# Routing of a four-layer kernel: row statistics and router weights moved to the stage before, four banks of logits, another order of two roots

**Trace summary.** How to read it: one execution, slowest core, us unless ns; L and a number is a source line. 1 busy time by engine, 2 the same in 40 slices (tenths; PEclk the granted TensorE clock), 3 DMA queues, 4 the chain that set the end, 5 groups by cost and what they waited for, 6 DMA issues and landing times. The chain is left out here.

```text
span 1444.9 us, 33019 instructions
## 1 busy us (share of the span) xinstructions
PE 1159.9 (80%) x10541; PEld 892.3 (62%) x10553; DVE 921.6 (64%) x2868; ACT 727.8 (50%) x1440; POOL 591.3 (41%) x654
## 2 busy tenths in 40 slices
PE   6999768999279758999554797539998499984998
PEld 3666558999146647999532454529998266661333
DVE  5666475656367585656664478675665589754774
ACT  4666344666045234666334655505664256644775
POOL 4221124443573214444376188315442777311000
PEclk9999857999689857999867999559999689996999
DMA  4231011222244222223466242202222412100000
GB/s 118 60 93 59 2 59 52 70 69 64 70 147 165 76 58 52 69 69 68 95 128 122 42 127 76 59 6 69 69 69 68 125 49 62 33 9 0 19 20 23
DMA packets 107590, 97.15 MB, mean 67 GB/s; under 512 B 28497, under 2 KB 89298, under 8 KB 107282
## 3 DMA queue, kind: packets, MB, share of 16 engines
q1 hardware_dynamic: 89106, 56.59, 14.6%
q0 software_dynamic: 13472, 27.37, 8.5%
q10 hardware_dynamic: 4896, 11.70, 2.3%
HBM read 68.07 MB, written 23.86 MB: 64 GB/s over the span
## 5 line engine op out<-in xcount | busy, mean ns | idle before, releaser
L1061 POOL DMA_INDIRECT L_ffn_e_xin<-normed_rows,L_ffn_row_token x224 | 211.2, 943 | 274.6 <-PE L_ffn_e_p_x L1129 188.7
L1098 DVE TENSOR_TENSOR L_ffn_e_hT<-L_ffn_e_p_h,L_ffn_w_b 128x512 f32<-128x512 f32 x224 | 154.9, 692 | 144.9 <-PE L_ffn_e_p_h L1123 144.6
L1123 PE MATMUL L_ffn_e_p_h<-L_ffn_e_xT,L_ffn_e_w 128*128 128x128 f32 x1792 | 243.1, 280 | 0.0
L1135 PE MATMUL L_ffn_e_p_y<-L_ffn_w_w,L_ffn_e_hT 128*128 x1792 | 236.1, 275 | 0.0
L1123 PEld LDWEIGHTS L_ffn_e_p_h<-L_ffn_e_xT,L_ffn_e_w 128*128 128x128 f32 x1792 | 224.5, 197 | 0.3 <-issue 0.3
L1085 ACT ACTIVATE L_ffn_e_hT<-L_ffn_e_hT 128x512 f32<-128x512 f32 x224 | 141.2, 630 | 162.1 <-DVE L_ffn_e_hT L1098 157.3
L1135 PEld LDWEIGHTS L_ffn_e_p_y<-L_ffn_w_w,L_ffn_e_hT 128*128 128x128 f32 x1792 | 217.5, 192 | 0.1
L1081 ACT ACTIVATE L_ffn_e_w<-L_ffn_w_w 128x512 f32 x224 | 137.3, 617 | 88.1 <-PEq L87 76.3
L168 POOL DMA_INDIRECT L_xattn_rows<-expert_rows,slot_back x128 | 128.7, 1006 | 59.1 <-issue 35.0
L435 DVE TENSOR_REDUCE L_xattn_mx<-L_xattn_p_s 128x16 f32<-128x1024 f32 x64 | 78.3, 1223 | 70.6 <-PE L_xattn_p_s L529 70.4
L308 POOL TENSOR_TENSOR residual<-residual,L_xattn_ysb 128x128 f32<-128x128 f32 x64 | 29.2, 456 | 168.8 <-ACT L_xattn_ysb L340 168.7
(11 more groups left out here) (345 smaller groups left out, 2092.6 us busy)
## 6 DMA issues: line engine op xcount, KB each, us to landing
expert_rows<-L_ffn_e_y SPq DMA_DIRECT2D x224, 64.0 KB, 1.6
L_xattn_cT<-in_ctxT_dram SPq DMA_DIRECT2D x32, 256.0 KB, 3.2
L_ffn_w_w<-in_L_ffn_w_dram SPq DMA_DIRECT2D x14, 512.0 KB, 4.4
normed_rows<-L_ffn_r_xn SPq DMA_DIRECT2D x24, 256.0 KB, 2.3
L_ffn_w_w<-in_L_ffn_w_dram ACTq DMA_DIRECT2D x8, 768.0 KB, 5.1
L_xattn_c<-in_ctx_dram SPq DMA_DIRECT2D x16, 256.0 KB, 5.4
L_xattn_Km<-L_xattn_KT SPq DMA_DIRECT2D x251, 16.0 KB
L_ffn_e_xin<-normed_rows,L_ffn_row_token POOLq DMA_INDIRECT x224
```

The costliest lines, as they stand in the source:

```text
L1061: nc.gpsimd.indirect_dma_start(out=xin[:, i % D, :], out_offset=None, in_=kit.normed[:, :], in_offset=bass.IndirectOffsetOnAxis(ap=r.row_t ...
L1098: nc.vector.tensor_tensor(hT[s][:, :, :], p_h[s % 2][:, :].rearrange("p (k t) -> p k t", t=P), kit.B1[:, bass.ds(expert[u + 2], 1), :].squ ...
L1123: ins = nc.tensor.matmul(p_h[s % 2][:, k * P:(k + 1) * P], w1[s][:, k * P:(k + 1) * P], xT[:, s, :], start=True, stop=True)
L1135: ins = nc.tensor.matmul(p_y[s % 2][:, 0:C], hT[(s + 2) % D][:, k, :], kit.W2[:, bass.ds(expert[u], 1), k, :].squeeze(1), start=(k == 0), ...
```

**Timings so far.**

- time, median of 3 runs: 1447.96 us (1446.9 to 1449.72)
- the profiled execution's own time: 1446.74 us
- span of the profile: 1444.9 us
- busy: TensorE, VectorE, ScalarE, GpSimd: 1159.9, 921.6, 727.8, 591.3 us
- the first routing stage, 173 to 202 us: TensorE busy: 20.90 of 29.00 us
- the first routing stage, 173 to 202 us: VectorE busy: 21.21 of 29.00 us

**Computes.**

```python
x = x + L0_xattn(_layernorm(x), ctx, ctx, ...)
x = x + L0_ffn(_layernorm(x), ...)          # and so on: L1, L2, L3

def _layernorm(x, axis=-1, eps=1e-05):
    m = jnp.mean(x, axis=axis, keepdims=True)
    v = jnp.var(x, axis=axis, keepdims=True)
    return (x - m) / jnp.sqrt(v + eps)

def L0_ffn(x, router_w, expert_w1, expert_b1, expert_w2, expert_b2):
    router_logits = jnp.einsum('bnc,ec->bne', x, router_w)
    router_probs = jax.nn.softmax(router_logits, axis=-1)
    expert_weights, expert_idx = jax.lax.top_k(router_probs, TOP_K)   # TOP_K = 2
    ...
```

**Patch.**

1. `kit` gets the router weights and the statistics of the rows (`row_stats`). The router arrays are loaded with the last part of the expert weights, in the mixing stage.
2. The mixing stages take `bn_stats` of each tile as soon as its new rows are there. Routing begins with `bn_aggr`.
3. The logits pass through four banks (two of them shared with later uses), rows are turned two groups ahead of their logits with three buffers, and ScalarE writes the normalised rows in smaller pieces, partly behind the last turn.
4. In the last mixing stage the roots of the first two groups stand at other places in GpSimd's order (-9 becomes -8, -2 becomes -4), and the bias is added two steps later.

```diff
             if g == 0:
-                return dict(added=(-10, -9), spread=-8, rooted=GT - FETCH, centred=-6, ...)
+                return dict(added=(-10, -9), spread=-8, rooted=-8 if results else -9, centred=-6, ...)
             if results and g == 1:
-                return dict(added=(-2, -1), spread=-1, rooted=-2, centred=0, ...)
+                return dict(added=(-2, -1), spread=-1, rooted=-4, centred=0, ...)
...
-                if (g := group_at(n, 3)) is not None:
+                if (g := group_at(n, 1 if results else 3)) is not None:
                     add_bias(g)
...
+            def spread_of(j):                       # mha, VectorE
+                v.wait_ge(y_added, j + 1)
+                nc.vector.bn_stats(kit.row_stats[:, j, :], X[:, j, :])
...
+                if inputs and tile(n - 4):
+                    spread_of(n - 4)
+            if inputs:
+                spread_of(TILES - 1)
...
+        R = MOES[tag].routed                        # load_experts, last part
+        engine.dma_start(kit.router_w[:, 0:R], A[f"{tag}_router_w"]).then_inc(kit.experts_in, 16)
+        engine.dma_start(kit.router_b[:, 0:R], A[f"{tag}_router_b"]...).then_inc(kit.experts_in, 16)
+        kit.experts_loaded += 64
...
-        @block.sync                                 # route
-            sp.dma_start(wr[:, :], A[f"{tag}_router_w"]).then_inc(weights, 16)
-            sp.dma_start(br[:, :], A[f"{tag}_router_b"]...).then_inc(weights, 16)
...
         @block.scalar
-            for g in range(NG + 3):
...
-                if g >= 3:
-                    act.wait_ge(shift_ready, (g - 3) * GT // PART + 1)
-                    for t in range((g - 3) * GT, (g - 2) * GT):
-                        ins = nc.scalar.activation(xn[:, t, :], X[:, t, :], ACT.Identity, ...)
+            for g in range(NG):
+                act.wait_ge(xT_ps, g + 1)
+                if g >= 3:
+                    act.wait_ge(logits_ps, g - 2)
+                nc.scalar.activation(xT[g % 3][:, :], p_x[g % 2][:, :], ACT.Copy).then_inc(xT_ready, 1)
...
+                if g >= 2:
+                    normalised(2 * (g - 2), 2)
+            normalised(2 * (NG - 2), T - 2 * (NG - 2))
...
         @block.tensor
-                if g >= 1:
-                    t = (g - 1) % 2
-                    pe.wait_ge(xT_ready, g)
-                    if g >= 3:
-                        pe.wait_ge(lg_read, g - 2)
+                if g >= 2:
+                    done = g - 2
+                    pe.wait_ge(xT_ready, done + 1)
+                    if done >= BANKS:
+                        pe.wait_ge(lg_read, done - BANKS + 1)
...
         @block.vector
             for q in range(PARTS):
                 for t in range(q * PART, (q + 1) * PART):
-                    ins = nc.vector.bn_stats(stats[:, t, :], X[:, t, :])
-                c.done(ins)
-                if q >= 1:
-                    center(q - 1)
-                c.sync()
-                for t in range(q * PART, (q + 1) * PART):
                     ins = nc.vector.bn_aggr(mv[:, t, :], stats[:, t, :])
                 c.step(ins)
                 ts(var[:, part(q)], mv[:, part(q), 1], LN_EPS, None, ALU.add).then_inc(var_ready, 1)
+            center(0)
             for g in range(NG):
+                if g in (1, 2, 4):
+                    center((1, 2, 4).index(g) + 1)
                 v.wait_ge(logits_ps, g + 1)
...
                     tt(xg, xg, p_y[:, :]...).then_inc(y_added, 1)        # attention, VectorE
+                    v.wait_ge(y_added, m + 2)
+                    kit.passed(v)
+                    for j in range(GT):
+                        t = bass.ds(m * GT + j, 1)
+                        nc.vector.bn_stats(kit.row_stats[:, t, :].squeeze(1), X[:, t, :].squeeze(1))
...
+            def spread_of(k):                       # mlstm, VectorE
+                v.wait_ge(y_added, k + 1 if k < NP - 2 else NP)
+                for j in range(2 * k, 2 * k + 2):
+                    nc.vector.bn_stats(kit.row_stats[:, j, :], X[:, j, :])
...
                     add_y((n - 7) // 2)
+                    spread_of((n - 7) // 2)
...
+            spread_of(NP - 1)
```

More of the change, by code:

```diff
@@ L56, in __init__ @@
         self.experts_loaded = 0
+        self.router_w, self.router_b = sb("router_w", [C, 16]), sb("router_b", [P, 16])
+        self.row_stats = sb("row_stats", [P, TILES, 6])
         self.normed = nc.dram_tensor("normed_rows", (TOK, C), FP32, kind="Internal").ap()
@@ L231, in rows_at @@
             if g == 0:
-                return dict(added=(-10, -9), spread=-8, rooted=GT - FETCH, centred=-6, scaled=(-5, -5), turned=-4, asked=-3)
+                return dict(added=(-10, -9), spread=-8, rooted=-8 if results else -9, centred=-6, scaled=(-5, -5), turned=-4, asked=-3)
             if results and g == 1:
-                return dict(added=(-2, -1), spread=-1, rooted=-2, centred=0, scaled=(0, 0), turned=at - 3, asked=at - 2)
+                return dict(added=(-2, -1), spread=-1, rooted=-4, centred=0, scaled=(0, 0), turned=at - 3, asked=at - 2)
             if results and g == 2:
@@ L659, in load_experts @@
         engine.dma_start(kit.B2[:, 0:E, :], A[f"{tag}_b2"].unsqueeze(0).to_broadcast([P, E, C])).then_inc(kit.experts_in, 16)
-        kit.experts_loaded += 32
+        R = MOES[tag].routed
+        engine.dma_start(kit.router_w[:, 0:R], A[f"{tag}_router_w"]).then_inc(kit.experts_in, 16)
+        engine.dma_start(kit.router_b[:, 0:R], A[f"{tag}_router_b"].rearrange("(a c) -> a c", a=1).to_broadcast([P, R])).then_inc(kit.experts_in, 16)
+        kit.experts_loaded += 64
 def moe(kit, tag):
@@ L700, in route @@
         iota, ident = kit.iota, kit.ident
-        wr, br, wsum = sb("wr", [C, R]), sb("br", [P, R]), sb("wsum", [P, R])
-        stats, mv = sb("stats", [P, T, 6]), sb("mv", [P, T, 2])
+        wr, br, wsum = kit.router_w, kit.router_b[:, 0:R], sb("wsum", [P, R])
+        weights = (kit.experts_in, kit.experts_loaded)
+        stats, mv = kit.row_stats, sb("mv", [P, T, 2])
         var, rstd, shift = sb("var", [P, T]), sb("rstd", [P, T]), sb("shift", [P, T])
         half_powers = sb("half_powers", [P, 2 * GT])
-        xn, xT = sb("xn", [P, T, C]), [sb(f"xT{i}", [C, GROUP]) for i in range(2)]
+        xn, xT = sb("xn", [P, T, C]), [sb(f"xT{i}", [C, GROUP]) for i in range(3)]
         offset = sb("offset", [P, T, R])
@@ L717, in route @@
         at_row, at_tile, token_at = ([sb(f"{n}{i}", [P, w, Q], F16) for i in range(2)] for n, w in (("at_row", P), ("at_tile", m.tiles), ("token_at", m.tiles)))
-        p_x, p_l = [ps(f"p_x{i}", [P, GROUP]) for i in range(2)], [ps(f"p_l{i}", [P, 512]) for i in range(2)]
+        p_x = [ps(f"p_x{i}", [P, GROUP]) for i in range(2)]
         p_w, p_not, p_tot, p_rows = (ps(n, [P, 512]) for n in ("p_w", "p_not", "p_tot", "p_rows"))
-        weights, wsum_ps, wsum_ready, halves_set, dve, var_ready, rstd_ready, shift_ready, spread, offset_ready = (
-            sem(n) for n in "weights wsum_ps wsum_ready halves_set dve var_ready rstd_ready shift_ready spread offset_ready".split())
+        p_l = [ps(f"p_l{i}", [P, 512]) for i in range(2)] + [p_rows, p_not]
+        wsum_ps, wsum_ready, halves_set, dve, var_ready, rstd_ready, shift_ready, spread, offset_ready = (
+            sem(n) for n in "wsum_ps wsum_ready halves_set dve var_ready rstd_ready shift_ready spread offset_ready".split())
         xn_ready, xT_ps, xT_ready, logits_ps, lg_read, lg_ready, topped, kept, blank = (
@@ L729, in route @@
         PARTS = T // PART
+        BANKS, WIDE = len(p_l), R
         ROUNDS = 1 if not m.fallback else E
@@ L736, in _ @@
         def _(sp):
-            sp.dma_start(wr[:, :], A[f"{tag}_router_w"]).then_inc(weights, 16)
-            sp.dma_start(br[:, :], A[f"{tag}_router_b"].rearrange("(a c) -> a c", a=1).to_broadcast([P, R])).then_inc(weights, 16)
             for g in range(NG):
@@ L753, in _ @@
                 if q == 0:
-                    pool.wait_ge(weights, 32)
+                    pool.wait_ge(*weights)
                     pool.wait_ge(wsum_ready, 1)
@@ L758, in _ @@
                 pool.wait_ge(spread, q + 1)
-                tt(offset[:, part(q), :], offset[:, part(q), :], br[:, :].unsqueeze(1).to_broadcast(some), ALU.add).then_inc(offset_ready, 1)
+                tt(offset[:, part(q), :], offset[:, part(q), :], br.unsqueeze(1).to_broadcast(some), ALU.add).then_inc(offset_ready, 1)
             nc.gpsimd.memset(restart[:, :, 1:T], 1.0).then_inc(blank, 1)
@@ L773, in _, with normalised @@
         def _(act):
-            for g in range(NG + 3):
-                if g == 1:
+            def normalised(first, count):
+                for t in range(first, first + count):
+                    act.wait_ge(shift_ready, t // PART + 1)
+                    ins = nc.scalar.activation(xn[:, t, :], X[:, t, :], ACT.Identity, bias=shift[:, t:t + 1], scale=rstd[:, t:t + 1])
+                    if t % GT == GT - 1:
+                        ins.then_inc(xn_ready, 1)
```

(33 more changed lines are left out.)

**After the run.** The kernel now needs 1.4% less time.

The changed kernel took 1427.02 us (median of 4 executions, 1418.85 to 1434.59) against 1447.43 us of the kernel before; the ratio is 0.986, 95% interval 0.9827 to 0.9894. The executions of the changed kernel lie 16 us apart, those of the kernel before 5 us (thirteen others of it, in the experiments, 8.6 us). The profiled execution is the longest of the four, 1434.59 us with a span of 1432.5 us; three more profiled executions (last experiment) took 1432.32, 1430.96 and 1434.82 us. The median of all seven is 1430.96 us, which lies inside the forecast range.

What follows compares the result with a forecast made beforehand. The prediction took TensorE, busy at a granted clock of 0.50, as the bound of routing. Its terms summed as 1447.96 - 10.7 + 2.3 - 4.8 = 1434.8 us, range 1428 to 1442 us.

Steps and rivals of the forecast that it cites:

- its two stops: In each routing stage TensorE waits 1.88 us for router weights and 1.69 us for a logits bank; both delay the end.
- the routing term: In the three routing stages, removing TensorE's waits saves 3.57 us each, 10.7 us in all.
- the second stop: In routing, TensorE waits 1.69 us until VectorE has read one of two logits banks; the change removes this.
- the mixing loops have room: In the second layer's attention, statistics of 0.87 us and a 0.16 us wait fit 1.31 us idle; other loops likewise.
- The prediction's rival: Mixing loops are bound by VectorE; 96 statistics add 30 us against 15.5 gained, giving 1462 us; chance of slower 0.04.
- The forecast's 2.3 us: Statistics of the last rows stay in the open, about 0.3, 1.0 and 1.0 us, adding 2.3 us.
- the roots of the last mixing stage: In the last mixing stage, an earlier root on GpSimd removes most of VectorE's 5.22 us wait, saving 4.8 us.
- a rise of TensorE's clock: In routing, TensorE's unbroken run might raise its clock, saving another 10 us; no separate chance given.

**Why the prediction was right in its direction and too small.**

**Main cause: TensorE's stops in routing are gone.** All of the profiled gain lies there: the three routing stages together took 80.52 us before and 66.38 us after, 14.1 us less, while everything else took 1.8 us more (span 1444.9 to 1432.5 us). The prediction said that TensorE, running at a granted clock of 0.50 of full speed, is the bound of routing, and that its two stops, for the router arrays and for a free bank of logits, delay the end. That was right: with only the router arrays loaded in the stage again, TensorE waits for them 1.86 us in the first stage, the three stages take 2.2, 3.7 and 2.2 us more than in the changed kernel, and the kernel takes 1439.5 us. The stop for the bank was never put back alone; before, it ended with VectorE's reading of the first logits, and in the changed kernel no row shows it.

**The step that failed: the size of the routing term.** The forecast took the first stage's 1.88 + 1.69 = 3.57 us for each of the three and had 10.7 us; measured were 4.16, 5.82 and 4.16 us, 14.1 in all. The stops of the other two stages stand in the kernel before, those of the second, with 16 experts, longer:

```profile
496.13 0.61 PE L798 MATMUL L_ffn_r_p_w<-L_ffn_r_wr,ones 128*128 128x16 f32 x2 [3.00 <-DMA L_ffn_r_br<-in_L_ffn_router_b_dram]
...
504.58 1.86 PE L811 MATMUL L_ffn_r_p_l<-L_ffn_r_wr,L_ffn_r_xT 128*128 128x16 f32 x8 [2.00 <-DVE L_ffn_logits L860]
...
911.13 0.60 PE L798 MATMUL L_ffn_r_p_w<-L_ffn_r_wr,ones 128*128 128x8 f32 x2 [1.85 <-DMA L_ffn_r_br<-in_L_ffn_router_b_dram]
...
919.28 1.85 PE L811 MATMUL L_ffn_r_p_l<-L_ffn_r_wr,L_ffn_r_xT 128*128 128x8 f32 x8 [1.70 <-DVE L_ffn_logits L860]
```

All six stops add up to 12.1 us. The other 2.1 us are busy time of TensorE, 62.26 us before and 60.20 after over the three stages. The longer opening of the change is not their cause: with the rows turned only one group ahead of their logits TensorE was busy for 60.05 us. With the wait for the router arrays back it was busy for 20.67 us in the first stage, against 20.30 without it and 20.90 before; the matmuls behind that wait take 0.59 us, and 0.44 without it. So a stop cost more than its idle time: there 2.22 us for a wait of 1.86.

**Half wrong: why the second stop went.** The prediction named the early statistics and the four banks together. With all 96 statistics back in routing the first stage still took 22.30 us, to the hundredth what it took without them, and the kernel 1430.9 us, whose interval overlaps that of the change. Four banks let TensorE run on while VectorE is late, and VectorE, at 1.2 us a group against 2.45, catches up. So behind four banks the moved statistics bought nothing that shows at a clock of 0.50. They count when the clock is up: in the second stage of the same run, which stood at 0.63, TensorE waited 2.50 us for VectorE in spite of the four banks, was busy for 16.55 us, and the stage took 22.40 us with VectorE busy for 20.72 of them. The moved statistics with two banks were not run. In the changed kernel VectorE waits for each group's logits in the first stage (1.49, 1.27, 1.15 us for the first three), so there two banks would have been free in time; that is argued, not shown.

**Right in the main: the mixing loops have room.** The prediction's rival, loops bound by VectorE and 30 us more there, did not come: the mixing stages took 688.4 us before and 689.9 after. In the second layer's attention VectorE's idle time per group shrank from 1.31 to 0.29 us, as the 0.87 us and the wait of 0.16 us filled it. The forecast's 2.3 us for the last rows of three layers was too much: in the second layer the last statistics delay routing by 1.0 us, as forecast, but in the third layer VectorE still waited 4.87 us for the next stage behind its last statistics (5.78 before), and in the first routing begins 1.5 us behind the last addition in both kernels.

**Wrong: the roots of the last mixing stage.** The prediction counted 4.8 of the 5.22 us that VectorE had waited for a root. The wait did go, and the third of 32 tiles came 5.67 us earlier; but the fourth was only 2.64 us ahead and the last 1.01, since the next groups waited for gathered rows (1.32 us) and for the next root (1.40 us), which GpSimd still issues in order. With the reorder alone the kernel took 0.9988 of the time before, interval 0.9971 to 1.0005. And with the reorder left out of the change the last tile stood 1.31 us ahead of before as well. In nine profiles with the new order the last tile came 169.6 to 173.6 us behind the stage's first gather, in two with the old order 172.4 and 173.7: what is left of the gain does not stand out from this scatter.

**Wrong: that the clock stays at 0.50 in routing.** The prediction weighed a rise of TensorE's clock and dismissed it, because TensorE had been busy for 6.00 of 6.00 us at 0.50 before. In the changed kernel routing opens with three groups of turns (transposes on TensorE) in a row, and with the same routing code a first stage took 22.30 us at 0.50, 19.18 us at 0.59 and 16.46 us at 0.71, with 1.00 over 4 us in the middle of the last. Whether this opening is what lets the clock rise is not shown: four of six profiles with it had no rise in the first stage, and neither had the one profile with the rows turned one group ahead. The Trainium skill, "TensorE: Matmul & The Clock Gate", Part 1 on the HAM clock gate, says that the chip judges activity in a window that runs free of the kernel, so that the point of the rise differs from run to run. The traces agree only in part: executions differ (22.30, 19.18 and 16.46 us), but in both stages that rose the first logits began 2.91 us after the start and took 1.28 and 1.22 us, between 1.71 at 0.50 and 0.96 behind the rise. So the clock rose at nearly the same point there; what differed was whether it rose and how long it stayed up. One more matmul a group, which nothing reads, went with a risen clock in two of the three stages of its profile, 16.62 and 17.16 us, and the kernel took 1421.2 us (ratio 0.982, interval 0.9793 to 0.9848, which overlaps that of the change).

**What stays open.** The terms were missed in both directions, 3.4 us too little in routing and 3 to 4 us too much for the roots. That they cancel and leave the profiled executions at 1431 to 1435 us, where the forecast was, is luck. The median of 1427.0 us is as low as it is by two executions of 1418.9 and 1423.7 us, which have no profile. Their mean clock was higher (0.879 and 0.873 against 0.870), and a rise in routing is worth 3 to 6 us a stage; but another execution with a mean clock of 0.875 had no rise in routing, and the mixing stages alone, with the same instructions, took 686.9 to 692.9 us in six profiles. So which it was is not shown.

**What to carry to other kernels.**

Between a producer that sets the pace and a late but faster consumer, buffers can be worth as much as moving the consumer's work away, as here with four banks at the lower clock; try the buffers first, and look again where the producer gets faster. Read the stops of every instance of a stage before multiplying those of one. A wait that ends early is worth what the engine behind it can keep: follow the gain over the next tiles until it is steady.

**What the hardware showed unexpectedly.**

TensorE ran whole routing stages at the lower of its two levels (granted 0.50, 1.2 GHz) while the profile shows it busy without a gap up to its last logits, 20.30 of 22.30 us; in other executions of the same instructions the clock rose to the upper level (granted 1.00, 2.4 GHz) behind the opening turns, and the stage took 16.46 us. Adding eight matmuls to a stage shortened it from 22.30 to 16.62 us where the clock rose, and lengthened it from 21.79 to 24.94 us where it did not.
